# Reordered steps behind the attention, and the product k times v taken from v's bank

**Profiler page.** The page is one execution under the profiler, slowest core; times in us unless marked ns, Lnnn a source line. Parts: engine busy times, 40 slices in busy tenths (PEclk is TensorE's granted clock), DMA queues, the critical chain, the costliest instruction groups (busy, mean ns, idle before and its releaser), DMA issues. The chain is left out here.

```text
span 516.3 us, 9195 instructions
## 1 busy us (share of the span) xinstructions
PE 438.0 (85%) x3418; PEld 209.7 (41%) x3418; DVE 392.5 (76%) x806; ACT 302.4 (59%) x453; POOL 241.9 (47%) x326
## 2 busy tenths in 40 slices
PE   1798858888888888888788969999799877889993
PEld 1463322222222222222132536746367344446673
DVE  4948987898988898989823475769955978766667
ACT  2387735686867786868567542264534545676550
POOL 5864716214241424141643382575572223498871
PEclk9999957999998999999898999999999999799998
DMA  8946600021314031412011210000000000000112
GB/s 282 299 148 174 171 13 0 3 69 41 96 35 103 27 93 37 102 28 50 19 24 43 66 21 1 0 2 2 0 1 0 1 1 2 1 2 0 42 42 81
DMA packets 23756, 27.35 MB, mean 53 GB/s; under 512 B 7296, under 2 KB 18560, under 8 KB 23712
## 3 DMA queue, kind: packets, MB, share of 16 engines
q1 hardware_dynamic: 22608, 25.85, 17.9%
q10 hardware_dynamic: 1104, 0.92, 0.6%
HBM read 17.97 MB, written 6.55 MB: 48 GB/s over the span
## 5 line engine op out<-in xcount | busy, mean ns | idle before, releaser
L1322 DVE TENSOR_REDUCE parts<-ps 128x4 f32<-128x512 f32 x288 | 179.7, 683 | 22.9 <-PE ps L755 21.0
L1044 ACT ACTIVATE probs<-ps 128x1024 f32<-128x1024 f32 (+1 forms) x192 | 143.9, 814 | 51.1 <-PE ps L780 50.7
L1208 POOL TENSOR_SCALAR_AFFINE_SELECT probs<-probs 128x512 f32<-128x512 f32 x64 | 42.9, 670 | 125.8 <-ACT probs L1044 125.8
L801 PE MATMUL ps<-probs,v_aug 128*32 128x512 f32 (+3 forms) x768 | 85.9, 521 | 2.2 <-POOL probs L1208 1.9
L1099 POOL TENSOR_TENSOR h_lo<-h,h_hi 128x512 f16<-128x512 f32 x64 | 74.6, 1194 | 14.0 <-ACT h_hi L449 10.6
L755 PE MATMUL ps<-k_st,q_st 48*128 48x128 f16 (+2 forms) x640 | 58.4, 270 | 21.6 <-DVE parts L1322 19.9
L780 PE MATMUL ps<-q_st,k_st 50*128 50x512 f16 (+3 forms) x384 | 54.7, 342 | 7.8 <-ACT probs L1044 6.3
L755 PEld LDWEIGHTS ps<-k_st,q_st 48*128 48x128 f16 x640 | 24.9, 96 | 69.3 <-DVE parts L1322 47.3
L925 ACT ACTIVATE act_out<-ps,sg_sb 128x512 f32<-128x512 f32 x32 | 22.0, 687 | 43.3 <-PE ps L644 43.3
L1312 DVE SCALAR_TENSOR_TENSOR h<-ps,su_sb,act_out 128x512 f32<-128x512 f32 x32 | 23.7, 743 | 23.4 <-ACT act_out L925 23.4
L780 PEld LDWEIGHTS ps<-q_st,k_st 50*128 50x128 f16 x384 | 15.0, 96 | 56.7 <-ACT probs L1044 42.7
(11 more groups left out here) (150 smaller groups left out, 829.5 us busy)
## 6 DMA issues: line engine op xcount, KB each, us to landing
qk_scratch<-qk SPq DMA_DIRECT2D x32, 128.0 KB
rec_b<-rec_scratch SPq DMA_DIRECT2D x32, 128.0 KB, 2.7
x<-in_x SPq DMA_DIRECT2D x4, 512.0 KB, 7.6
q_st<-qk_scratch SPq DMA_DIRECT2D x16, 128.0 KB, 2.7
k_st<-qk_scratch SPq DMA_DIRECT2D x16, 128.0 KB, 2.5
attn<-o_sb SPq DMA_DIRECT2D x32, 64.0 KB, 2.3
out_x<-x SPq DMA_DIRECT2D x3, 512.0 KB, 2.9
w12f<-in_w1t SPq DMA_DIRECT2D x1, 1024.0 KB, 12.0
```

Source lines behind the costliest of these rows:

```text
L801: last = nc.tensor.matmul(ps_o[32 * h:32 * h + 32, at:at + w], v_aug[:, tile, VW * head:VW * head + 32], probs[:, n % 3, h, 0:w], start=j ...
L1044: nc.scalar.activation(probs[:, n % 3, 2 * pair:2 * pair + 2, 0:w], ps_s[:, pair, :, 0:w], ACT.Exp, scale=0.25 / (QS * QS)).then_inc(exp_d ...
L1208: nc.gpsimd.affine_select(out=tri, in_=tri, compare_op=ALU.is_ge, fill=0.0, base=0, pattern=[[0, QUAD], [1, P]], channel_multiplier=-1).th ...
L1322: nc.vector.tensor_reduce(dst, src, axis=AX_X, op=ALU.max).then_inc(max_read, 1)
```

**Starting point.**

| | before |
|---|---|
| time, median of 3 runs (lowest to highest) | 516.1 us (514.2 to 516.94) |
| the profiled execution's own time | 518.08 us |
| its span | 516.3 us |
| TensorE busy | 438.0 us (85%) |
| VectorE busy | 392.5 us (76%) |
| ScalarE busy | 302.4 us (59%) |
| GpSimd busy | 241.9 us (47%) |
| mean granted TensorE clock | 0.96 |

**Task.**

```python
x = x + _layernorm(_L0_attn_ref(_layernorm(x), Wq, bq, Wk, bk, Wv, bv, Wo, bo))   # causal softmax, 16 heads
x = x + _layernorm(_L0_ffn_ref(_layernorm(x), w_gate, w_up, w_down, s_gate, s_up, s_down))
x = x + _layernorm(_L1_attn_ref(_layernorm(x), W, b))
x = x + _layernorm(_L1_ffn_ref(_layernorm(x), w1, b1, w2, b2))                    # ternary weights, gelu

def _L0_ffn_ref(...):
    gate = jax.nn.silu(_qmatmul(x, w_gate, s_gate))
    up = _qmatmul(x, w_up, s_up)
    return _qmatmul(gate * up, w_down, s_down)        # the product, times s_down by column

def _L1_attn_ref(x, W, b):
    q, k, v = jnp.split(x @ W + b, 3, axis=-1)
    qn = q / jnp.linalg.norm(q, axis=1, keepdims=True)   # over the 1024 tokens of a batch
    kn = k / jnp.linalg.norm(k, axis=1, keepdims=True)
    kv = jnp.sum(kn * v, axis=1, keepdims=True)
    return qn * kv
```

**Change tried.** The steps up to UP:1.3 get a new order. The scaling of DOWN1's output by s_down becomes a step of its own, SCALE1. In the second attention, the sum of k times v is taken with v straight from its PSUM banks, without the bias; the bias's part is bias times the sum of k, which ScalarE accumulates while it copies k, and which GpSimd adds. q is scaled one chunk at a time, and BACK waits for its own chunk. One small Silu call stands on ScalarE ahead of the list's first steps of that engine.

```diff
         for word in (
-                "WO:0.0 WO:0.1 WO:0.2 WO:0.3 STAT0:0 ADD0:0 LNS1:0 LNN1:0 TURN1:0 LOW1:0 WO:1.0 GU:0.0 WO:1.1 GU:0.1 "
-                "WO:1.2 WO:1.3 GU:0.2 RECIP:7 STAT0:1 GU:0.3 GU:0.4 ADD0:1 NORM:7 GU:0.5 LNS1:1 GU:0.6 GU:0.7 TURN1:1 "
-                "WO:2.0 WO:2.1 LNN1:1 WO:2.2 LOW1:1 GU:1.0 WO:2.3 GU:1.1 DOWN1:0.0 STAT0:2 GU:1.2 DOWN1:0.1 DOWN1:0.2 "
...
-                "LNN2:1 DOWN1:3.0 STAT1:2 DOWN1:3.1 ADD1:2 LNS2:2 STAT1:3 LOW2:1 DOWN1:3.2 KV:0 QKV:0.0 QKV:0.1 ADD1:3 "
-                "DOWN1:3.3 TURN2:1 QKV:0.2 QKV:1.0 QKV:1.1 QKV:1.2 LNN2:2 TURN2:2 LNS2:3 KV:1 LOW2:2 LNN2:3 QKV:2.0 "
-                "BACK:0 FACTOR:0 STAT2:0 TURN2:3 LOW2:3 QKV:2.1 QKV:2.2 ADD2:0 QKV:3.0 KV:2 LNS3:0 BACK:1 STAT2:1 LNN3:0 "
-                "QKV:3.1 KV:3 LOW3:0 ADD2:1 QKV:3.2 FACTOR:1 LNS3:1 TURN3:0 STAT2:2 UP:0.0 UP:0.1 LNN3:1 BACK:2 ADD2:2 "
-                "UP:0.2 TURN3:1 LOW3:1 UP:0.3 BACK:3 LNS3:2 STAT2:3 UP:1.0 LNN3:2 UP:1.1 ADD2:3 UP:1.2 LNS3:3 LOW3:2 "
+                "WO:0.0 WO:0.1 WO:0.2 WO:0.3 STAT0:0 ADD0:0 LNS1:0 LNN1:0 TURN1:0 LOW1:0 WO:1.0 WO:1.1 WO:1.2 WO:1.3 "
+                "GU:0.0 STAT0:1 RECIP:7 GU:0.1 ADD0:1 GU:0.2 LNS1:1 NORM:7 GU:0.3 LNN1:1 GU:0.4 GU:0.5 GU:0.6 GU:0.7 "
+                "TURN1:1 WO:2.0 WO:2.1 LOW1:1 WO:2.2 WO:2.3 GU:1.0 STAT0:2 GU:1.1 DOWN1:0.0 GU:1.2 ADD0:2 DOWN1:0.1 "
+                "DOWN1:0.2 DOWN1:0.3 LNS1:2 GU:1.3 SCALE1:0 STAT1:0 WO:3.0 GU:1.4 WO:3.1 WO:3.2 LNN1:2 WO:3.3 ADD1:0 "
...
+                "LNN2:1 DOWN1:2.1 DOWN1:2.2 DOWN1:2.3 TURN2:1 SCALE1:2 DOWN1:3.0 STAT1:2 LOW2:1 DOWN1:3.1 ADD1:2 "
+                "DOWN1:3.2 LNS2:2 DOWN1:3.3 SCALE1:3 STAT1:3 LNN2:2 QKV:0.0 ADD1:3 QKV:0.1 TURN2:2 LNS2:3 QKV:0.2 KV:0 "
+                "QKV:1.0 LOW2:2 LNN2:3 QKV:1.1 TURN2:3 QKV:1.2 KV:1 LOW2:3 FACTOR:0 QKV:2.0 QKV:2.1 BACK:0 QKV:2.2 KV:2 "
+                "STAT2:0 BACK:1 QKV:3.0 ADD2:0 LNS3:0 QKV:3.1 STAT2:1 LNN3:0 QKV:3.2 ADD2:1 TURN3:0 LOW3:0 KV:3 LNS3:1 "
+                "FACTOR:1 UP:0.0 UP:0.1 LNN3:1 BACK:2 STAT2:2 ADD2:2 UP:0.2 TURN3:1 LOW3:1 UP:0.3 BACK:3 LNS3:2 STAT2:3 "
+                "UP:1.0 LNN3:2 UP:1.1 ADD2:3 UP:1.2 LNS3:3 LOW3:2 "
...
                     elif kind == "BACK":
                         ps = take_slot(s)
-                        pe.wait_ge(q_scaled, c // CB + 1)
+                        pe.wait_ge(q_scaled, c + 1)
...
-                                nc.scalar.activation(kt32[:, i, :], src, ACT.Identity, bias=bias, scale=sc).then_inc(k_done, 1)
+                                nc.scalar.activation(kt32[:, i, :], src, ACT.Identity, bias=bias, scale=sc,
+                                                     accum_out=sums[:, 2, i, c:c + 1]).then_inc(k_done, 1)
...
+                act.wait_ge(scales_made, 3)
+                nc.scalar.activation(table[:], sg_sb[:, 0:1], ACT.Silu)
+
                 for s in LATE:
                     stage(s)
...
-                        pool.wait_ge(kv_done, 2 * CB * (b + 1))
+                        pool.wait_ge(k_done, 2 * CB * (b + 1))
                         t = tot[:, b]
-                        then(pool, "pool", nc.gpsimd.tensor_tensor(t, sums[:, :, :, CB * b], sums[:, :, :, CB * b + 1], ALU.add))
+                        then(pool, "pool", nc.gpsimd.tensor_tensor(t[:, 0:3], sums[:, 0:3, :, CB * b], sums[:, 0:3, :, CB * b + 1],
+                                                                   ALU.add))
                         half = minus_half[:, 0:2 * KC].rearrange("p (a k) -> p a k", a=2)
                         then(pool, "pool", nc.gpsimd.tensor_tensor(t[:, 0:2], t[:, 0:2], half, ALU.pow))
-                        then(pool, "pool", nc.gpsimd.tensor_tensor(t[:, 2], t[:, 2], t[:, 1], ALU.mult))
-                        nc.gpsimd.tensor_tensor(t[:, 2], t[:, 2], t[:, 0], ALU.mult).then_inc(factor_done, 1)
+                        then(pool, "pool", nc.gpsimd.tensor_tensor(t[:, 2], t[:, 2], bl_sb[:, 2 * KC:3 * KC], ALU.mult))
+                        then(pool, "pool", nc.gpsimd.tensor_tensor(t[:, 1], t[:, 1], t[:, 0], ALU.mult))
+                        pool.wait_ge(kv_done, 2 * CB * (b + 1))
+                        then(pool, "pool", nc.gpsimd.tensor_tensor(t[:, 3], sums[:, 3, :, CB * b], sums[:, 3, :, CB * b + 1], ALU.add))
+                        then(pool, "pool", nc.gpsimd.tensor_tensor(t[:, 3], t[:, 3], t[:, 2], ALU.add))
+                        nc.gpsimd.tensor_tensor(t[:, 3], t[:, 3], t[:, 1], ALU.mult).then_inc(factor_done, 1)
...
+                    elif kind == "SCALE1":
+                        source = ("DOWN1", c)
+                        dve.wait_ge(slot_made, filled[source])
+                        dve.wait_ge(x_final, sum(t[0].startswith("ADD") for t in ORDER[:ORDER.index(s)]))
+                        row = sd_b[:].unsqueeze(1).broadcast_to([P, TC, D])
+                        nc.vector.tensor_tensor(y[:], slot_of(source).rearrange("p (i d) -> p i d", d=D), row,
+                                                ALU.mult).then_inc(slot_free, 1)
...
                         if kind == "STAT1":
-                            row = sd_b[:].unsqueeze(1).broadcast_to([P, TC, D])
-                            nc.vector.tensor_tensor(y[:], src, row, ALU.mult).then_inc(slot_free, 1)
...
                         for i in range(2):
-                            if c >= 1:
-                                dve.wait_ge(kv_done, 2 * (c - 1) + i + 1)
-                            then(dve, "dve", nc.vector.tensor_scalar(vt32[:, i, :], pair_of(v_blocks)[:, i, :], 1.0 / (XS * WS),
-                                                                     bl_sb[:, 4 + i:5 + i], ALU.mult, ALU.add))
                             dve.wait_ge(k_done, 2 * c + i + 1)
...
-                            nc.vector.tensor_tensor_reduce(kv_junk[:], vt32[:, i, :], kt32[:, i, :], 1.0, 0.0, ALU.mult, ALU.add,
-                                                           sums[:, 2, i, c:c + 1]).then_inc(kv_done, 1)
+                            nc.vector.tensor_tensor_reduce(kv_junk[:], pair_of(v_blocks)[:, i, :], kt32[:, i, :], 1.0 / (XS * WS), 0.0,
+                                                           ALU.mult, ALU.add, sums[:, 3, i, c:c + 1]).then_inc(kv_done, 1)
                     elif kind == "FACTOR":
                         dve.wait_ge(factor_done, c + 1)
-                        for k in range(KC):
-                            q = qt[:, k, c * S:(c + 1) * S]
-                            last = nc.vector.tensor_scalar(q, q, tot[:, c, 2, k:k + 1], None, ALU.mult)
-                        last.then_inc(q_scaled, 1)
+                        for chunk in range(CB * c, CB * (c + 1)):
+                            for k in range(KC):
+                                q = qt[:, k, chunk * CH:(chunk + 1) * CH]
+                                last = nc.vector.tensor_scalar(q, q, tot[:, c, 3, k:k + 1], None, ALU.mult)
+                            last.then_inc(q_scaled, 1)
```

More of the change, by code:

```diff
@@ L98, in sandwich @@
         owed = sb(whole, "owed", [P, NT], F32)
+        table = sb(whole, "table", [P, 1], F32)
         owes = sb(whole, "owes", [P, TC], F32)
@@ L335, in sandwich @@
         kt32 = sb(ph, "kt32", [P, 2, CH], F32)
-        vt32 = sb(ph, "vt32", [P, 2, CH], F32)
-        sums = sb(ph, "sums", [P, 3, KC, NC], F32)
-        tot = sb(ph, "tot", [P, B, 3, KC], F32)
+        sums = sb(ph, "sums", [P, 4, KC, NC], F32)
+        tot = sb(ph, "tot", [P, B, 4, KC], F32)
         sq_junk = sb(ph, "sq_junk", [P, CH], BF16)
@@ L414, in sandwich @@
                 freed[(BEFORE["STAT" + s[0][-1]], *s[1:])] = x_final, adds[("STAT" + s[0][-1], *s[1:])]
-            elif s[0] in ("STAT1", "ADD3") or s[0].startswith("LOW"):
+            elif s[0] in ("SCALE1", "ADD3") or s[0].startswith("LOW"):
                 last_reads += 1
```

**Forecast.** TensorE was taken to set the pace behind the attention, losing time in a few gaps each ended by VectorE. Gains of 5 + 2.5 - 1 = 6.5 us gave 509.6 us, range 504.5 to 514.5.

**After the run.** The edit cost 2.7% of the run time.

| | before | after |
|---|---|---|
| time, median of 4 runs (lowest to highest) | 516.52 us (514.2 to 517.02) | 531.35 us (528.33 to 533.89) |
| the profiled execution's own time | 518.08 us | 531.42 us |
| its span | 516.3 us | 529.7 us |
| TensorE busy | 438.0 us | 442.5 us |
| VectorE busy | 392.5 us | 393.0 us |

The kernel became slower: the ratio is 1.0273, with a 95% interval of 1.0239 to 1.0306. (The quotient of the two medians in the table is 1.0287; the ratios in this text are the recorded ones, which come with their intervals.) The span grew by 13.4 us. In both profiles the list of steps begins at 284 us (WO:0.0 at 283.86 before and at 284.01 after), so all of it lies behind the attention.

What follows compares the result with a forecast made beforehand.

Steps and rivals of the forecast that it cites:

- Those four steps should cover even a slow xn: Ahead of the first feed-forward's second transpose: LNN1:1 four gate/up steps earlier closes the gap, 4.3 us plus 0.7 us clock, 5 us.
- 1 us is set against new waits: Whole new order: an allowance of 1 us, subtracted from the gains, for waits that the change might add.
- The gain of 2.5 us in the second attention: Second attention: VectorE loses eight biased copies of v, 6.0 us; of TensorE's 6.0 us idle, 2.5 us come back.
- The price on ScalarE: Second attention: one accumulator read added to each of eight copies of k, 0.210 us each or 1.7 us, in idle time.
- The way to the other side that the prediction named: Late final normalisation delays chunk 2's projection; later back transposes widen the last feed-forward's gap by 4 us: about 518 us.
- The clock: Behind the gap at the first feed-forward's second transpose, 5 us ran at granted clock 0.79; 0.7 us counted as gain.

**Why the prediction was wrong.**

The forecast was 6.5 us faster; the kernel became 14.8 us slower (531.35 against 516.52 us). The main cause is the new order of the steps. VectorE, ScalarE and GpSimd each work through the list in order, and the new list puts steps that wait ahead of work that TensorE needs. The new arithmetic in the old order took 514.38 us at a ratio of 0.9946, so the order alone costs 3.27% of the time before. Four places of it put new waits on TensorE, each told below. With three of them mended in the new order (statistics and factor moved by one place, GpSimd held back once) the kernel took 516.24 us at a ratio of 0.9954, so these three carry nearly all of the loss; with the fourth as well it took 511.28 us at 0.9866.

**"Those four steps should cover even a slow xn", 5 us gained: this step failed.** The prediction saw that the four tiles of xn, the normalised chunk 1 that TensorE transposes next, take 4.83 us beside GpSimd's subtractions, and that they now come four gate/up steps ahead of their transpose. It asked only whether the transpose would still wait. It didn't ask what stands behind xn in VectorE's queue. That is h, the product of gate and up, of the gate/up step just ahead of xn, and making h frees that step's pair of PSUM banks. There are two pairs, so TensorE got through one of the four steps and then stood 6.02 us. Besides, xn took 6.01 us, since the final normalisation of the attention (2.34 us) came to lie beside it as well. Instead of a gain of 5 us the stretch up to the transpose lost 4.6 us. A wait added to GpSimd alone, so that it begins when xn is done, took xn to 1.38 us, TensorE's wait to 1.39 us and the kernel 7.1 us down. So xn is slow because of its neighbour, and TensorE's wait follows from that. Even then the transpose of chunk 1 began only 2.1 us earlier than before the change (21.3 against 23.4 us from the first projection step), not 5.

**"1 us is set against new waits": the term that was mis-sized.** The prediction never walked the new list engine by engine. Three further waits were to be read there, 11.3 us together against the 1 us that was set. The statistics of chunk 2's projection stand ahead of the first DOWN1, and GpSimd waited 8.11 us for them with three low halves behind it that DOWN1 needs: 3.97 us of wait, 4.9 us in all; moving that one step back brought 6.0 us. The last h of chunk 3 stands behind the scaling of chunk 2's DOWN1, which waits for TensorE: 3.04 us of wait, 1.11 when moved. The factor of the second batch stands behind the next layernorm's statistics: 4.34 us of wait. With the two changed over the wait was gone, but the delayed normalisation then held TensorE for 2.46 us; the stretch became 3.7 us shorter in the trace and the time 2.9 us shorter, a gain that the intervals of the times alone don't show. Run alone, the move of the statistics, the held GpSimd and the factor's move gave 1.16, 1.38 and 0.56% of the time before, 3.10 in sum; together they gave 3.19, so within the intervals the waits are separate faults. The move at the last h was tried only on top of these. It gave 0.88% more, of which the trace behind the attention shows 1.8 us, 0.35%.

**The gain of 2.5 us in the second attention: right in size.** With the old order, where this part can be seen by itself, the new arithmetic gave 2.8 us, with an interval of 1.7 to 4.0; TensorE's waits for xt_lo, the low half of the transposed chunk, fell from 7.3 to 5.7 us, and the rest came with a higher granted clock behind a shorter wait (0.83 against 0.70 in the 10 us from the first UP matmul). The price on ScalarE was foreseen too: eight accumulator reads of 0.200 us, 1.6 us, against 1.7 us predicted. In the changed kernel, which has the new order as well, the same work, from the first QKV matmul to the first UP matmul, took 41.3 us against 44.0 us before, once a quarter of a DOWN1 and a transpose that only the old order has in there are taken out (1.75 and 0.87 us). The loss from the order was far larger.

**The way to the other side that the prediction named** (a late final normalisation holds up the projection of chunk 2, and later back transposes widen the gap ahead of the last feed-forward by 4 us) was not the one that came. The projection of chunk 2 never waited for its rows of the attention. The gap ahead of the last feed-forward did grow, but from 3.25 to 5.18 us (2.80 at the transpose and 2.38 at the first UP), not by 4 us. The danger was of this kind, a step that comes too late for TensorE, but the new waits of 6.0, 4.0, 3.0 and 4.3 us lay in other places.

**The clock** is part of the price of most of the waits; the prediction counted 0.7 us of it as a gain. TensorE's busy time rose from 438.0 to 442.5 us with the same matmuls. In stretches of 10 us that hold the waits of 6.0, 4.0 and 4.3 us the granted clock had a mean of 0.66, 0.66 and 0.67; around the wait of 3.0 us it was 1.00. Behind the wait of 6.02 us the matmuls of the feed-forward began 0.43 us apart in place of 0.216 for about 4 us, which is the level of 1.2 GHz against 2.4. The 10 us from the start of that wait had a mean of 0.67, against 0.83 in the 10 us from the start of the wait of 4.33 us that the kernel before had ahead of the same transpose.

By the Trainium skill, page "SBUF — State Buffer", section "Who interferes with whom", a VectorE instruction in a two-port mode and a GpSimd instruction hold a common pair of ports for a whole instruction, and the other waits. The trace agrees: xn, four instructions, took 1.38 us alone, 3.16 us beside two low halves of 2.3 us and 6.01 us beside four (5.86 us of GpSimd work), about one GpSimd instruction for each tile; whether xn runs in such a mode no run shows by itself. By the Trainium skill, page "PSUM — Partial Sum Buffer", section "Engine vs sequencer instructions", the queues of ScalarE, VectorE and GpSimd are strictly first in, first out. The trace agrees here as well: GpSimd sat idle from 310.80 to 318.91 us ahead of the statistics, while two of the low halves behind them had had their inputs since 311.69 and 313.42 us.

**What to carry to other kernels.**

When the order of a tuned list changes, walk each engine's queue for itself: for every step that may wait, ask what stands behind it that TensorE needs, and how soon. More distance between a producer and its reader helps only if what lies between doesn't itself wait for something behind the producer in the same queue. A slow instruction beside GpSimd can be cheaper to cure by holding GpSimd back for a microsecond than by moving the instruction.

**What the runs showed of the hardware.**

- The same wait was answered by two clocks. Ahead of the first DOWN1 step of chunk 3 TensorE stood 3.04 us in five profiles, with the same steps around it. In the changed kernel, and in the one with three places mended, the granted clock of the 10 us from the start of the wait was 1.00. With each of the three mended alone (the statistics moved, GpSimd held, the factor moved) it was 0.83, and 13 to 18 of the next 64 matmuls took longer than 0.27 us, mostly 0.42, which cost 1.7, 1.7 and 1.3 us. So the gain of one edit, read from the whole of one profile, carries an uncertainty of that size: by whole traces the three gained 3.5, 6.1 and 1.7 us alone and 16.3 us together, while read each in its own stretch they gained 5.6, 6.7 and 3.7 us alone, 16.0 in sum. What decides between the two clocks is open.
- Not every VectorE instruction is slowed beside GpSimd. In the kernel before, h at 295.61 us, with one input in PSUM and one in SBUF, ran beside a low half (295.34 to 296.50 us) and kept its 0.75 us, where four tiles of xn, with their input and output in SBUF, took 4.83 us beside five such in that kernel and 1.38 us with GpSimd held back.
- The attention, ahead of all that was edited, ended between 281.3 and 284.8 us in the eight profiles. The spread, 3.5 us or 0.7%, is of the size of some of the gains told here, so two single profiles are best compared from a mark behind it.
